# Two normalisation passes of a fused adaLN + Mamba + expert-attention layer move from VectorE to GpSimd

## The chip, the cores and the metric

The kernel runs on all 8 cores of one Trainium2 chip, as one program. Four cores share one of two sequences; each core runs the whole state-space part for its sequence and returns four row tiles of the output. The metric is the device time in microseconds (us) of the slowest core. Lower is better.

Every core has TensorE (PE, matrix products and transposes), VectorE (DVE), ScalarE (ACT) and GpSimd (POOL), and SyncE (SP), which issues the transfers. The engines work from queues of their own and wait for each other on semaphores.

## What is computed

Shortened from the reference; `x` is 2 sequences of 2048 tokens with 256 channels.

```python
h = _layernorm(x) * (1 + ca) + sa                  # subtract the mean, multiply by 1/root
x = x + ga * mamba(h)                              # below
h = _layernorm(x) * (1 + cb) + sb
x = x + gb * experts(h)                            # below

def mamba(x):
    xn = rmsnorm(x);  xm, z = split(xn @ W_in.T)
    u = silu(conv4(xm));  dt, B, C = split(u @ W_x.T);  delta = softplus(dt @ W_dt.T + b)
    for t: state = exp(delta*A) * state + (delta*u) * B;  y = state . C   # 64 states a channel
    return ((y + u*D) * silu(z)) @ W_out.T + x

def experts(x):
    n1 = layernorm(x);  rw = gating(n1)            # weights of 8 experts for each token
    q, k, v = sums over the experts of rw * (n1 @ W);  causal attention;  output experts
    n2 = layernorm(hs);  8 gated feed-forward experts
```

## The kernel before, in words

The 2048 tokens are cut into `CH` = 4 chunks of 512. The scan over tokens is one VectorE instruction, TENSOR_TENSOR_SCAN, for 128 channels of one of the 64 states. So a chunk has 64 *steps* (`NS`), one for each state, and the program counts k = 64 c + n: step n of chunk c. A step consists of

- ScalarE: four ACTIVATEs `dBT` (L1283) and four `dA` (L1294), ahead of the scans;
- TensorE: transposes of `dBT` into the PSUM banks `dBu` (L1001) and, two steps behind, the sum over the states in `yT` (L1015);
- VectorE: four scans (L1673) into one of five state buffers (`out_w`, `first_keys`, `first_values` and two named `hst`), taken in turn;
- GpSimd: a copy of the last column (`hlast`, L1448) and one TENSOR_TENSOR that multiplies the whole state, 128x2048, by C (L1451). TensorE's sum of the step waits for it.

There is buffering for two steps in `dA` and `dBT`, three banks in `dBu` and five states.

Between the steps stands side work, at steps that are written out by hand. While chunk c is scanned, the first half of the layer is done for chunk c + 1 (the *chunk ahead*: its normalisation, products, convolution) and the second half for chunk c - 1 (the *chunk behind*: gate, output product, two layer norms, expert gate, keys and values). `FILL` says at which step TensorE fills a bank with what (`"n"` is the transposed normalised tile, `"g"` the gate logits); names such as `NORM_X`, `NORM_2` and `SQUARE_N` give the step of a piece of work on VectorE or ScalarE. Each engine runs its side work of step n after its part of the step.

A layer norm goes like this: VectorE takes mean and variance of each row (BATCH_NORM_STATS2), ScalarE computes an inverse root (`root_table`), VectorE refines it by three instructions on 128x4 (`root_finish`, L171, L172, L173: TENSOR_TENSOR, then twice SCALAR_TENSOR_TENSOR, each waiting for the one before), and then passes over the four row tiles subtract the mean and multiply by the root. For x of the chunk ahead the passes are `center` (L294, on `xt`); for the second norm of the chunk behind they are in `norm_second` (L1595, from `hs`, which is a view of `hn`, into `nb2`, which is a view of `x1`).

GpSimd's multiplication and VectorE's side work are held apart by *marks*: where `vector_busy(k)` is true, VectorE writes one column (`mark`, MEMSET L1759) after its side work of step k, and GpSimd waits for it (semaphore `s_free`) before its copy and multiplication of step k. Where it is false, GpSimd waits only for the scans of step k. At step 23 of chunks 2 and 3 VectorE also signals, behind `norm_second`, that the keys of an earlier chunk are summed (`combined`, `s_kv`); TensorE's transposes of them (`turn_k`, L981) wait for that.

## Time and profile before

| | us |
|---|---|
| median of 3 runs | 1769.3 (1767.3 to 1771.11) |
| the profiled execution, own time | 1768.38 |
| its span on the slowest core (core 5) | 1766.6 |
| spans of the 8 cores | 1742.0 to 1766.6 |
| PE, DVE, ACT, POOL busy | 1508.6, 1521.7, 1422.0, 1201.9 |
| mean granted TensorE clock, by core | 0.934 to 0.955 |

The span runs from a core's first to its last instruction. Busy time is the sum of an engine's instructions; the records of two that follow each other can overlap a little. The steps fill the time from about 91 us to 1570 us; the rest is set-up, the attention of the last tile and the feed-forward experts. All stretches below are of core 5.

### The profile page before, as it was taken

The numbers are of one execution on the slowest core, as the hardware profiler recorded it, in microseconds if no ns is written. First come the engines' busy times: TensorE is split into PE (matmuls) and PEld (weight loads), VectorE is DVE, ScalarE is ACT, GpSimd is POOL, SyncE is SP. The second block draws the span as 40 slices with busy tenths as digits, with TensorE's granted clock in tenths as the row PEclk, the third lists the DMA queues.
The fourth block names the chain that finished last, engine by engine and source line by source line (L and its number), as shares of the span: only waits on it lengthen the run. The fifth ranks groups of instructions, "written<-read, shape, count | busy, mean of one in ns | idle before, by whom it ended". The sixth has DMA issues, their size and how long they took to land. (4 is left out here: it accounts for less than half of the span.)

```text
span 1766.6 us, 27891 instructions; the slowest of 8 cores (1742.0 to 1766.6 us)
## 1 busy us (share of the span) xinstructions
PE 1508.6 (85%) x10340; PEld 1275.3 (72%) x10340; DVE 1521.7 (86%) x2035; ACT 1422.0 (80%) x2317; POOL 1201.9 (68%) x469
## 2 busy tenths in 40 slices
PE   5779977977798788999898889899987989988988
PEld 3368766767686677788786768788876878876645
DVE  3299998989899999999999998999999999965643
ACT  2599999999898889999897998999988989932121
POOL 1079978889697787888787786798877878830000
PEclk8677898989999999999998998999989999998879
DMA  3325233223632324226643323246322112360400
GB/s 87 98 56 65 49 60 52 90 43 55 161 61 50 53 49 87 68 53 120 102 81 36 76 40 91 53 67 143 78 51 52 54 54 61 72 179 19 154 2 12
DMA packets 78902, 125.17 MB, mean 71 GB/s; under 512 B 5744, under 2 KB 38000, under 8 KB 77232
## 3 DMA queue, kind: packets, MB, share of 16 engines
q1 hardware_dynamic: 78768, 123.40, 34.1%
q8 instruction: 82, 1.34, 0.3%
q14 instruction: 52, 0.43, 0.1%
HBM read 109.23 MB, written 14.16 MB: 70 GB/s over the span
## 5 line engine op out<-in xcount | busy, mean ns | idle before, releaser
L1001 PE MATMUL dBu<-ident,dBT 128*128 128x128 f32 x4096 | 664.0, 287 | 168.5 <-ACT dBT L1283 50.5
L1001 PEld LDWEIGHTS dBu<-ident,dBT 128*128 128x128 f32 x4096 | 484.0, 146 | 313.1 <-DVE hst L1673 69.0
L1283 ACT ACTIVATE dBT<-duT,bT 128x512 f32<-128x512 f32 x1024 | 653.2, 710 | 41.3 <-PE dBu L1001 40.7
L1294 ACT ACTIVATE dA<-delta,a_neg 128x512 f32<-128x512 f32 x1024 | 652.6, 710 | 0.1
L1673 DVE TENSOR_TENSOR_SCAN hst<-dA,hlast,dBu 128x512 f32<-128x512 f32 x408 | 488.9, 1260 | 35.7 <-PE dBu L1001 20.0
L1451 POOL TENSOR_TENSOR hst<-hst,cbc 128x2048 f32<-128x2048 f32 x102 | 464.6, 4555 | 30.9 <-DVE mark L1759 23.2
L1673 DVE TENSOR_TENSOR_SCAN out_w<-dA,hlast,dBu 128x512 f32<-128x512 f32 x208 | 249.7, 1259 | 29.7 <-PE dBu L1001 22.9
L1015 PE MATMUL yT<-ident,hst 128*128 128x128 f32 x1632 | 252.7, 280 | 5.2 <-ACT duT L1240 4.1
L1673 DVE TENSOR_TENSOR_SCAN first_keys<-dA,hlast,dBu 128x512 f32<-128x512 f32 x204 | 245.9, 1261 | 12.0 <-PE dBu L1001 9.1
L1673 DVE TENSOR_TENSOR_SCAN first_values<-dA,hlast,dBu 128x512 f32<-128x512 f32 x204 | 245.0, 1260 | 6.4 <-ACT dA L1294 3.5
L1451 POOL TENSOR_TENSOR first_keys<-first_keys,cbc 128x2048 f32<-128x2048 f32 x51 | 232.2, 4554 | 23.5 <-DVE mark L1759 15.8
L1451 POOL TENSOR_TENSOR first_values<-first_values,cbc 128x2048 f32<-128x2048 f32 x51 | 232.3, 4554 | 16.2 <-DVE mark L1759 12.8
L1451 POOL TENSOR_TENSOR out_w<-out_w,cbc 128x2048 f32<-128x2048 f32 x51 | 232.1, 4550 | 14.6 <-DVE mark L1759 9.9
L1015 PEld LDWEIGHTS yT<-ident,hst 128*128 128x128 f32 x1632 | 198.4, 145 | 5.9 <-issue 4.5
L1015 PE MATMUL yT<-ident,out_w 128*128 128x128 f32 x832 | 129.7, 281 | 0.5 <-DVE out_w L1765 0.5
L1015 PE MATMUL yT<-ident,first_values 128*128 128x128 f32 x816 | 128.0, 281 | 0.5 <-ACT duT L1240 0.5
L1015 PE MATMUL yT<-ident,first_keys 128*128 128x128 f32 x816 | 126.8, 280 | 0.0
L972 PE MATMUL side<-wkv,n1T 128*128 128x256 f32 x408 | 104.7, 387 | 4.8 <-DVE acc L1647 3.6
L1015 PEld LDWEIGHTS yT<-ident,out_w 128*128 128x128 f32 x832 | 102.1, 146 | 0.7 <-DVE out_w L1765 0.7
L1015 PEld LDWEIGHTS yT<-ident,first_values 128*128 128x128 f32 x816 | 100.7, 147 | 0.7 <-issue 0.7
L1015 PEld LDWEIGHTS yT<-ident,first_keys 128*128 128x128 f32 x816 | 99.5, 145 | 0.0
L972 PEld LDWEIGHTS side<-wkv,n1T 128*128 128x128 f32 x408 | 71.9, 193 | 12.9 <-DVE acc L1647 4.2
(304 smaller groups left out, 1279.2 us busy)
## 6 DMA issues: line engine op xcount, KB each, us to landing
cbc<-c_dram SPq DMA_DIRECT2D x128, 512.0 KB, 7.0
wkv<-in_kv SPq DMA_DIRECT2D x32, 256.0 KB, 7.8
win<-in_WinT SPq DMA_DIRECT2D x8, 512.0 KB, 6.8
u_dram<-u SPq DMA_DIRECT2D x4, 1024.0 KB, 10.5
z_dram<-zs SPq DMA_DIRECT2D x4, 1024.0 KB, 11.6
xm<-u_dram SPq DMA_DIRECT2D x4, 1024.0 KB, 12.8
u<-z_dram SPq DMA_DIRECT2D x4, 1024.0 KB, 15.3
wkv<-in_q SPq DMA_DIRECT2D x16, 256.0 KB, 6.5
```

What stands on the lines that cost most here:

```text
L972: last = nc.tensor.matmul(bank[:, e * width:(e + 1) * width], rows, w, start=(k == 0), stop=(k == KC - 1))
L1001: last = nc.tensor.transpose(dst, dBT[q][:, i, cols], ident[:])
L1015: last = nc.tensor.matmul(yT[:, i, m * P:(m + 1) * P], hst[k % HR][:, m, i * P:(i + 1) * P], ident[:], is_transpose=True, start=(n == 0 an ...
L1283: last = nc.scalar.activation(dBT[q][:, i, :], duT[c % 2][:, i, :], ACT.Copy, scale=bT[c % 2][:, i, n:n + 1])
L1294: nc.scalar.activation(dA[k % 2][:, m, :], delta[c % 2][:, m, :], ACT.Exp, scale=a_neg[:, m, n:n + 1]).then_inc(s_dA, 1)
L1451: nc.gpsimd.tensor_tensor(state, state, cbc[g % 2][:, w, :].unsqueeze(1).to_broadcast([P, ND, BANK]), ALU.mult).then_inc(s_hc, 1)
L1673: nc.vector.tensor_tensor_scan(hst[k % HR][:, m, :], dA[k % 2][:, m, :], dBu[at % DR][:], hlast[:, m, n:n + 1], ALU.mult, ALU.add).then_in ...
```

## The change

The passes over x (`center`) and those of the second norm (`second_center`) are issued on GpSimd, behind its multiplication of steps 4 and 23. VectorE does `root_finish` and signals by a new semaphore (`s_root_x`, `s_root_n`). `root_finish` for x comes at step 4 instead of 5; the passes stood at steps 5 and 6. Steps 5 and 6 lose the mark on account of x, and step 23 loses its mark (in chunks 1 to 3 steps 4 to 7 keep theirs for other work). The transposes of the second norm move from steps 25 and 26 to 26 and 27, and the squares of it on ScalarE from 27 to 28. The passes over x of chunk 0 and those of the second norm of chunk 3, which lie outside the steps, stay on VectorE. So GpSimd gets six groups of four passes, at steps 4 of chunks 0 to 2 and at steps 23 of chunks 1 to 3.

```diff
-FILL = {"y": (3, 4, 5, 6), "o": (11, 13, 14, 15), "n": (25, 26), "g": (28, 29),
+FILL = {"y": (3, 4, 5, 6), "o": (11, 13, 14, 15), "n": (26, 27), "g": (28, 29),
...
-STATS_X, ROOT_X, NORM_X, SQUARE_X, RMS, ROOT_RMS, RMS_OUT, SCALE_X = 2, 3, (5, 6), 11, 13, 14, 15, 17
+STATS_X, ROOT_X, NORM_X, SQUARE_X, RMS, ROOT_RMS, RMS_OUT, SCALE_X = 2, 3, 4, 11, 13, 14, 15, 17
...
 STATS_1, PICK_X, ROOT_1, NORM_1, STATS_2, ROOT_2, NORM_2, PICK_H, SQUARE_N, PICK_N = (
-    17, 16, 18, (19, 20), 21, 22, 23, 24, 27, 39)
+    17, 16, 18, (19, 20), 21, 22, 23, 24, 28, 39)
...
-                                                                              *NORM_1, STATS_2, PICK_H, NORM_2, PICK_N,
+                                                                              *NORM_1, STATS_2, PICK_H, PICK_N,
                                                                               *GATE, WEIGHTS}
-                    pre = {STATS_X, *NORM_X, RMS, RMS_OUT, SCALE_X, *CONV, TIMES_U}
+                    pre = {STATS_X, RMS, RMS_OUT, SCALE_X, *CONV, TIMES_U}
...
+                def second_center(engine):
+                    for i in range(TPC):
+                        engine.tensor_scalar(nb2[:, i, :], hs[:, i, :], stat["n2"][:, i, 0:1], root_of["n2"][:, i:i + 1],
+                                             ALU.subtract, ALU.mult).then_inc(s_nb2, 1)
...
+                        c = k // NS
+                        if n == NORM_X and c + 1 < CH:
+                            pool.wait_ge(s_root_x, c + 1)
+                            center(nc.gpsimd, range(TPC))
+                        if n == NORM_2 and c:
+                            pool.wait_ge(s_root_n, c)
+                            pool.wait_ge(s_pick_x, c)
+                            second_center(nc.gpsimd)
...
-                    def norm_x(c, tiles):
-                        if tiles[0] == 0:
-                            root_finish(dve, then, ("x", c))
-                        center(tiles)
+                    def finish_x(c):
+                        root_finish(dve, then, ("x", c))
+                        dve.sem_inc(s_root_x, 1)
...
                             if n == NORM_2:
-                                norm_second(c - 1)
+                                root_finish(dve, then, ("n2", c - 1))
+                                dve.sem_inc(s_root_n, 1)
...
-                            if n in NORM_X:
-                                norm_x(c + 1, (0, 1) if n == NORM_X[0] else (2, 3))
+                            if n == NORM_X:
+                                finish_x(c + 1)
```

GpSimd's queue at step 23 of chunk 1, before, with the semaphores that each row waits for (`z_scan` counts the scans, `z_free` the marks, `z_last` the copies, `z_cb` the loads of C):

```order
L1448 COPY hlast<-first_keys 128x4 [waits z_scan,z_cb1]
L1451 TENSOR_TENSOR first_keys<-first_keys,cbc 128x2048 [waits z_last]
L1448 COPY hlast<-first_values 128x4 [waits z_scan,z_free]
L1451 TENSOR_TENSOR first_values<-first_values,cbc 128x2048 [waits z_last]
L1448 COPY hlast<-hst 128x4 [waits z_scan,z_free,z_cb0]
```

And now:

```order
L1454 COPY hlast<-first_keys 128x4 [waits z_scan,z_cb1]
L1457 TENSOR_TENSOR first_keys<-first_keys,cbc 128x2048 [waits z_last]
L1454 COPY hlast<-first_values 128x4 [waits z_scan]
L1457 TENSOR_TENSOR first_values<-first_values,cbc 128x2048 [waits z_last]
L654 TENSOR_SCALAR x<-hn,stat_n,root 128x256 [waits pick_x,q_root_n]
L654 TENSOR_SCALAR x<-hn,stat_n,root 128x256 x3
L1454 COPY hlast<-hst 128x4 [waits z_scan,z_free,z_cb0]
```

The copy and multiplication of step 23 (`first_values`) no longer wait for a mark, and four passes stand between that multiplication and the one of step 24.

VectorE's queue at the same step, before (the rows of L1673 are the scans):

```order
L1673 SCALAR_TENSOR_TENSOR first_values<-dA,hlast,dBu 128x512 [waits z_dA,z_dBu] x3
L171 TENSOR_TENSOR root_step<-root 128x4 [waits root_out,pick_x]
L172 SCALAR_TENSOR_TENSOR root_step<-root_step,root_arg 128x4 [waits p_v]
L173 SCALAR_TENSOR_TENSOR root<-root_step,root 128x4 [waits p_v]
L1595 TENSOR_SCALAR x<-hn,stat_n,root 128x256 [waits p_v]
L1595 TENSOR_SCALAR x<-hn,stat_n,root 128x256 x3
L1759 MEMSET mark 128x1 [waits q_nb2]
L1673 SCALAR_TENSOR_TENSOR hst<-dA,hlast,dBu 128x512 [waits z_dBu,z_dA,z_last,z_acc]
```

And now:

```order
L1684 SCALAR_TENSOR_TENSOR first_values<-dA,hlast,dBu 128x512 [waits z_dA,z_dBu] x3
L171 TENSOR_TENSOR root_step<-root 128x4 [waits root_out]
L172 SCALAR_TENSOR_TENSOR root_step<-root_step,root_arg 128x4 [waits p_v]
L173 SCALAR_TENSOR_TENSOR root<-root_step,root 128x4 [waits p_v]
L1684 SCALAR_TENSOR_TENSOR hst<-dA,hlast,dBu 128x512 [waits p_v,z_dBu,z_dA,z_last,z_acc]
```

The three small instructions of `root_finish` stay, the four passes and the mark behind them are gone. (`L1684` is the old `L1673`, `L1454` and `L1457` the old `L1448` and `L1451`.)

## Rows read from the trace of the kernel before

**Rows 1.** Busy time in two stretches; columns: stretch, length, busy us (instructions), clock, DMA
```profile
463.00:840.00 377.00, 329.15 (x2428) 283.23 (x2428) 357.31 (x457) 344.65 (x560) 298.84 (x129) 0.98 0.38 72
600.00:660.00 60.00, 51.42 (x388) 42.28 (x387) 59.93 (x70) 55.22 (x91) 49.05 (x23) 1.00 0.26 55
```

**Rows 2.** Timeline, chunk 1, steps 23 and 24; columns: start us, length us, engine, line
```profile
583.29 4.56 POOL L1451 TENSOR_TENSOR first_keys<-first_keys,cbc 128x2048 f32<-128x2048 f32 x1
...
587.49 0.38 DVE L171 TENSOR_TENSOR root_step<-root 128x4 f32<-128x4 f32 x1
...
588.10 0.16 DVE L173 SCALAR_TENSOR_TENSOR root<-root_step,root 128x4 f32<-128x4 f32 x1
588.30 1.38 DVE L1595 TENSOR_SCALAR x<-hn,stat_n,root 128x256 f32<-128x256 f32 x4
...
589.87 0.19 POOL L1448 COPY hlast<-first_values 128x4 f32<-128x4 f32 x1 [2.03 <-DVE mark L1759]
589.89 4.79 DVE L1673 TENSOR_TENSOR_SCAN hst<-dA,hlast,dBu 128x512 f32<-128x512 f32 x4
590.14 4.53 POOL L1451 TENSOR_TENSOR first_values<-first_values,cbc 128x2048 f32<-128x2048 f32 x1
...
596.42 1.28 DVE L1673 TENSOR_TENSOR_SCAN hst<-dA,hlast,dBu 128x512 f32<-128x512 f32 x1
```

**Rows 3.** Timeline, chunk 2, steps 4 and 5
```profile
852.40 4.58 POOL L1451 TENSOR_TENSOR first_values<-first_values,cbc 128x2048 f32<-128x2048 f32 x1
854.48 0.66 DVE L1535 TENSOR_TENSOR u<-u,side 128x512 f32<-128x512 f32 x1
855.06 1.93 DVE L171 TENSOR_TENSOR root_step<-root 128x4 f32<-128x4 f32 x1
```

**Rows 4.** GpSimd's instructions by line; columns: form, busy us, mean ns of one, idle before
```profile
L1451 POOL TENSOR_TENSOR hst<-hst,cbc 128x2048 f32<-128x2048 f32 x102 | 464.6, 4555 | 30.9 <-DVE mark L1759 23.2 <-DVE hst L1673 1.5
...
L367 POOL TENSOR_SCALAR diag_d<-ident,cols 128x128 f32<-128x128 f32 x4 | 2.4, 611 | 2.0 <-DMA cols<-in_cols 2.0
L1436 POOL TENSOR_SCALAR cmask_b<-hst,reach 128x512 bf16<-128x512 f32 x1 | 2.0, 2022 | 0.1
```

**Rows 5.** Timeline, chunk 0, steps 4 to 6
```profile
116.71 4.77 DVE L1673 TENSOR_TENSOR_SCAN out_w<-dA,hlast,dBu 128x512 f32<-128x512 f32 x4
...
117.36 4.55 POOL L1451 TENSOR_TENSOR hst<-hst,cbc 128x2048 f32<-128x2048 f32 x1
...
122.37 0.73 DVE L294 TENSOR_SCALAR xt<-xt,stat_x,root 128x256 f32<-128x256 f32 x2
123.03 1.27 DVE L1673 TENSOR_TENSOR_SCAN first_keys<-dA,hlast,dBu 128x512 f32<-128x512 f32 x1
...
124.36 0.75 PE L1001 MATMUL dBu<-ident,dBT 128*128 128x128 f32 x4 [1.14 <-DVE first_keys L1673]
...
127.06 1.32 ACT L1283 ACTIVATE dBT<-duT,bT 128x512 f32<-128x512 f32 x2
```

**Rows 6.** Timeline, chunk 1, step 10: ScalarE's wait for the turned x
```profile
505.35 0.78 ACT L301 ACTIVATE hn<-side,mod_col 128x512 f32<-128x512 f32 x1 [1.28 <-PE side L298]
```

**Rows 7.** Timeline, chunk 2, step 23
```profile
960.14 4.53 POOL L1451 TENSOR_TENSOR out_w<-out_w,cbc 128x2048 f32<-128x2048 f32 x1
965.37 0.14 DVE L171 TENSOR_TENSOR root_step<-root 128x4 f32<-128x4 f32 x1
```

**Rows 8.** Timeline, chunk 3, step 23
```profile
1333.79 4.54 POOL L1451 TENSOR_TENSOR hst<-hst,cbc 128x2048 f32<-128x2048 f32 x1 [0.29 <-DVE hst L1673]
1338.62 0.16 DVE L173 SCALAR_TENSOR_TENSOR root<-root_step,root 128x4 f32<-128x4 f32 x1
1340.43 0.45 PE L981 MATMUL side<-ident,acc 128*128 128x128 f32 x1 [4.46 <-DVEq L1657]
```

**Rows 9.** Timeline, chunk 1: the squares on ScalarE, the gate logits on TensorE
```profile
610.42 1.06 ACT L1256 ACTIVATE hn<-n1T 128x1024 f32<-128x1024 f32 x1
620.22 0.51 PE L946 MATMUL side<-simn,n1T 128*128 128x8 f32 x4
```

More of the change, by code:

```diff
@@ L290, in adaln_mamba_moe, with center @@
             rms = root[:, root_at["rms"]]
-            def center(tiles):
+            def center(engine, tiles):
                 for i in tiles:
-                    nc.vector.tensor_scalar(xt[:, i, :], xt[:, i, :], stat["x"][:, i, 0:1], root_of["x"][:, i:i + 1],
+                    engine.tensor_scalar(xt[:, i, :], xt[:, i, :], stat["x"][:, i, 0:1], root_of["x"][:, i:i + 1],
                                             ALU.subtract, ALU.mult).then_inc(s_h, 1)
@@ L452, in _ @@
                     root_finish(dve, then, ("x", 0))
-                    center(range(TPC))
+                    center(nc.vector, range(TPC))
                     dve.wait_ge(u_col, 1)
@@ L547, in adaln_mamba_moe @@
                     sem("p_" + n) for n in ("v", "conv", "silu", "sp", "du"))
+                s_root_x, s_root_n = sem("p_root_x"), sem("q_root_n")
                 s_conv0, s_u0, s_sp0 = (sem("first_" + n) for n in ("conv", "u", "sp"))
@@ L1593, in norm_second @@
                         root_finish(dve, then, ("n2", c))
-                        for i in range(TPC):
-                            nc.vector.tensor_scalar(nb2[:, i, :], hs[:, i, :], stat["n2"][:, i, 0:1],
-                                                    root_of["n2"][:, i:i + 1], ALU.subtract, ALU.mult).then_inc(s_nb2, 1)
+                        second_center(nc.vector)
                         dve.wait_ge(s_nb2, (c + 1) * TPC)
```

## Prediction

> **What bounds the kernel now.** I read the busy times by stretch first, then the timelines around the places that the change touches, then GpSimd's instructions by line. In a chunk all engines are near each other [rows 1]: of 377 us VectorE is busy 357.3, ScalarE 344.7, TensorE 329.2, GpSimd 298.8. The reader should see two things there. VectorE leads by little, so work taken from it counts only where it is the one that the others wait for; and GpSimd has room on the whole. Steps 23 to 33 of a middle chunk are such a place: VectorE is busy 59.93 of 60 us there [rows 1]. Chunk 0 is not: around its step 5 ScalarE's instructions follow each other without a wait [rows 5]. One step of four scans takes VectorE 4.7 us to the next instruction (4.79, less a small overlap), one step of GpSimd 4.56 for the multiplication and 0.27 for the copy ahead of it (589.87 to 590.14) [rows 2]. So in steps without side work GpSimd has next to no room, and in steps with it as much as the side work lasts.
>
> **What leaves VectorE.** Passes over x: the next scan starts 0.66 us after each pair (122.37 to 123.03 [rows 5]), so 1.3 us for four. Passes of the second norm: 588.30 to 589.89, 1.6 us with the wait behind them and the mark [rows 2]. Three times each, that is 8.7 us of VectorE's time; in chunk 0 its 1.3 are hidden behind ScalarE and worth nothing.
>
> **What GpSimd gets.** The trace has no pass of 128x256 on GpSimd. Its TENSOR_SCALAR of 128x128 takes 0.611 us and that of 128x512 2.022 [rows 4]; doubled and halved they bound one of 256 columns by 1.22 and 1.01. I take 1.1 us, 4.4 for four. That no row has this form with both scalars from memory leaves the lower rate of the multiplication (4555 ns for 2048 columns, 0.57 for 256) as the far bound.
>
> **The step on which most rests: who holds off whom.** In chunk 2 the first small instruction of the root, two operands in SBUF, 128x4, starts at 855.06 under GpSimd's multiplication (852.40 to 856.98), and ends at 856.99, 1.93 us instead of 0.14 [rows 3, 7]. The one before it, with an operand in PSUM (L1535), is not lengthened. In chunk 1 the same: 0.38 us, ended at 587.87, two hundredths behind the multiplication's end at 587.85 [rows 2]. So VectorE's instructions with two SBUF operands wait until GpSimd's has ended. The longest wait shown is 1.8 us; whether a whole 4.55 us is waited no row shows, and the bounds are 0 and 4.5. I take the whole, since both waits end with GpSimd's instruction and not earlier. The Trainium skill (SBUF — State Buffer, Who interferes with whom) says that a VectorE instruction with two SBUF inputs and a GpSimd instruction that reads SBUF exclude each other for the whole instruction; the two waits agree, and without that rule the stalls below could be as short as 1.8 us and the sum some 8 us lower.
>
> The mark held these two apart: the multiplication of a step began behind the root and the passes. Now the marks of step 23, and of step 4 in chunk 0 (which never had one), don't cover the root. GpSimd's next multiplication starts 0.27 us behind the end of the last one or behind the scans, whichever is later, while the root takes 0.6 us (587.49 or later to 588.26) and its last instruction starts 0.2 to 0.4 us behind that same end. The multiplication gets between them, and the third instruction waits for all of it. Behind it in VectorE's queue stand the next scans.
>
> **The sum, by place.**
> - *Step 23, chunk 1* [rows 2]: GpSimd 583.29 + 4.56 = 587.85; its next multiplication at about 588.07, two us earlier than before, to 592.6. L173 is due at 588.10 and ends at 592.65. Scans 592.7 to 597.4, the pick of h (L1548, L1550), 1.8 us as before (594.6 to 596.42), to 599.2. Before: 596.42. **+2.8 us.** The four passes (592.8 to 597.2) lie under the scans. VectorE is the bound here, so nothing absorbs it.
> - *Step 23, chunk 3* [rows 8]: multiplication ended 1338.33, the root's third instruction due at 1338.62; caught as well. TensorE here waited 4.46 us for the signal behind the passes (L981, 1340.43). The signal moves from 1340.4 to 1343.2: **+2.8**; uncaught it would come at 1338.9, 1.5 earlier.
> - *Step 23, chunk 2* [rows 7]: the scans ended 0.7 us behind the multiplication (964.67), the root runs 965.37 to 965.90, and GpSimd would start at about 965.86, 0.2 for the signal and 0.27 for the copy. That is a margin of 0.1 us. Escaped: scans 1.6 us earlier, but then the three L1550, also with two SBUF operands, meet the four passes one by one: each waits up to one pass, 2.6 us in all, **+1.0**. Caught: +2.8. I take **+1.9**.
> - *Step 4, chunk 0* [rows 5]: the multiplication of step 4 starts at 117.36, the root 116.71 to about 117.6 is caught until 121.9. Scans of step 6 start at 126.9 instead of 123.03. ScalarE's dBT at 127.06 needs the transposes of step 6, done at 125.11 before and 3.9 later now, 129.0; so ScalarE, the bound, loses **+1.8** (0 if uncaught, 3.8 without its lead).
> - *Step 4, chunk 1* [rows 6]: the mark is kept; VectorE wins 1.3 us. ScalarE waits for TensorE at 505.35, so up to 1.3 is passed on. But GpSimd is behind by 4.4 us less some 0.7 in each step with side work, and TensorE's sums wait for it. Between 0 and 1.3; I take **-0.5**.
> - *Step 4, chunk 2* [rows 3]: the root moves ahead of the late multiplication and saves its 1.8 us beside the 1.3: up to -3.1, again less what GpSimd's lag gives TensorE. **-2.3.**
> - *Logits and squares*: the gate logits keep their step. The squares stood 9.8 us ahead of them (610.42 to 620.22 [rows 9]); one step later leaves some 4. **0**, and as long as that cover stands. The transposes one step later have the same room.
>
> Together 2.8 + 2.8 + 1.9 + 1.8 - 0.5 - 2.3 = **+6.5 us**. The profiled execution took 1768.4, so 1774.9; it stands 0.9 below the median of the runs, and I say **1775**. Less than 0.2%, 3.5 us, can't be told from no change here.
>
> **The rivals.**
> 1. *The small instructions slip through* (the lock is not asked for, or GpSimd's copy and semaphore take longer). For it: chunk 2 would by 0.1 us. Against it: the waits in [rows 2, 3]. Then chunk 0 gives 0, step 23 gives +1.0, +1.0 and -0.5 (its signal 1.5 earlier), with -0.5 and -2.3: -1.3, **1767.5**, no change.
> 2. *VectorE's relief wins.* The same, and a pass on GpSimd takes no longer than on VectorE, 1.38 / 4 or some 0.4 us [rows 2]. The passes fit into the slack, and the six places give 0, -1.3, -3.1, -0.8, -0.8, -1.5: -7.5, **1761**. It decides below some 0.7 us for a pass. The Trainium skill (GPSIMD Engine Reference, Engine selection) puts one-input work on GpSimd at roughly line rate, which would be this rival; the 0.611 us for 128 columns [rows 4] speaks against it.
> 3. *GpSimd becomes the bound.* If a pass takes 2 us or more, four take 8, more than the 4.7 us of scans that hide them at step 23 and than the lag that TensorE bears at step 4; some 3 us more at each of six places: **1793**. Against it: both rows of its kind are below.
>
> **Chances.** The forecast 0.56; rival 1 0.18; rival 2 0.10; rival 3 0.06; the rest, 0.10, is a mixture (one or two roots caught), half of it on either side of +0.2%. Faster by over 0.2%: rival 2 and a third of rival 1, 0.16. Slower by over 0.2%: the forecast, rival 3 and some of the rest, less a part of the forecast whose catches are absorbed, 0.59. The remainder, 0.25, is the same. The range: with the catches whole and no gain at step 4, 1768.4 + 2.8 * 3 + 3.8 = 1780.6; below, it takes in rival 1 and the near half of what lies between it and rival 2: 1764 to 1781.
>
> **What would show it.** L173 or L172 of some 4.5 us at step 23 of chunks 1 and 3 and at step 4 of chunk 0, each ended with a multiplication of GpSimd; TensorE's wait at L981 in chunk 3 near 7 us instead of 4.46; the L171 of 1.93 us gone; a TENSOR_SCALAR on GpSimd of 1.0 to 1.2 us; scans in chunk 0 from 4 us late. Wrong it would be if all L171 to L173 stay at 0.14 to 0.5 us, or if the passes take half of what I say.

## The result, and the profile after

| | before | after |
|---|---|---|
| executions compared, us | 1767.0 to 1771.1 (6) | 1775.9, 1776.7, 1781.7, 1784.9 |
| ratio | | **1.0067**, 95% interval 1.0040 to 1.0094 |
| the profiled execution, own time | 1768.4 | 1784.9 |
| its span | 1766.6 (core 5) | 1783.1 (core 2) |

The changed kernel is slower by 0.67%, 11.9 us, where +6.5 was predicted (1775, range 1764 to 1781). By the ratio it is at 1781, at the upper edge of the range; the median of all its six executions is 1783.3, with two in it in which the cores of a die had a lower clock and which the ratio leaves out. Measured again on another occasion the ratio was 1.0063 (1.0038 to 1.0088).

First the page of the profile after (busy us, share of the span, instructions), and the spans of two of its cores. I read core 5 again where I can, since all rows of before are of that core.

```profile
PE 1508.1 (85%) x10340; PEld 1278.1 (72%) x10340; DVE 1528.3 (86%) x2006; ACT 1421.7 (80%) x2317; POOL 1230.3 (69%) x493
```
```profile
core 2: 1783.1 us, clock 0.937
...
core 5: 1777.5 us, clock 0.940
```

GpSimd is busy 28.4 us more than in the profile before, about 24 passes of 1.2. VectorE gave 24 passes away and is still busy 6.6 us *more* (1521.7 before): something in its queue has become longer. The page after is of core 2 and the one before of core 5; core 5 against itself gives 28.0 and 7.9 us. GpSimd's passes by line, on core 5 (busy us, mean ns of one, idle before):

```profile
L294 POOL TENSOR_SCALAR xt<-xt,stat_x,root 128x256 f32<-128x256 f32 x12 | 14.5, 1221 | 0.2 <-DVEq L1489 0.2
L654 POOL TENSOR_SCALAR x<-hn,stat_n,root 128x256 f32<-128x256 f32 x12 | 14.5, 1220 | 0.7 <-DVEq L1708 0.7
```

1.22 us each, against 0.41 for the same pass on VectorE. Where VectorE lost time, the timeline of core 5 shows; first chunk 0, steps 3 to 5, which answer to [rows 5]:

```profile
117.27 4.51 POOL L1457 TENSOR_TENSOR hst<-hst,cbc 128x2048 f32<-128x2048 f32 x1
117.30 4.50 DVE L173 SCALAR_TENSOR_TENSOR root<-root_step,root 128x4 f32<-128x4 f32 x1
121.97 4.83 POOL L294 TENSOR_SCALAR xt<-xt,stat_x,root 128x256 f32<-128x256 f32 x4 [0.19 <-DVEq L1489]
122.05 4.80 DVE L1684 TENSOR_TENSOR_SCAN out_w<-dA,hlast,dBu 128x512 f32<-128x512 f32 x4 [0.24 <-DVE root L173]
```

An instruction on 512 numbers takes 4.50 us. It started 0.03 us behind the multiplication and ended with it. Chunk 1, step 23, core 5, answering to [rows 2]:

```profile
591.88 0.37 DVE L171 TENSOR_TENSOR root_step<-root 128x4 f32<-128x4 f32 x1
592.28 0.16 DVE L172 SCALAR_TENSOR_TENSOR root_step<-root_step,root_arg 128x4 f32<-128x4 f32 x1
592.44 4.51 POOL L1457 TENSOR_TENSOR first_values<-first_values,cbc 128x2048 f32<-128x2048 f32 x1
592.48 4.50 DVE L173 SCALAR_TENSOR_TENSOR root<-root_step,root 128x4 f32<-128x4 f32 x1
597.14 4.83 POOL L654 TENSOR_SCALAR x<-hn,stat_n,root 128x256 f32<-128x256 f32 x4 [0.18 <-DVEq L1708]
597.29 4.80 DVE L1684 TENSOR_TENSOR_SCAN hst<-dA,hlast,dBu 128x512 f32<-128x512 f32 x4 [0.31 <-ACT dA L1300]
```

And step 23 of chunks 2 and 3, core 5, with TensorE's wait for the signal (L987 is the old L981), answering to [rows 7, 8]:

```profile
975.04 4.51 POOL L1457 TENSOR_TENSOR first_keys<-first_keys,cbc 128x2048 f32<-128x2048 f32 x1
975.07 4.49 DVE L173 SCALAR_TENSOR_TENSOR root<-root_step,root 128x4 f32<-128x4 f32 x1
...
1350.55 4.50 POOL L1457 TENSOR_TENSOR out_w<-out_w,cbc 128x2048 f32<-128x2048 f32 x1
1350.56 4.50 DVE L172 SCALAR_TENSOR_TENSOR root_step<-root_step,root_arg 128x4 f32<-128x4 f32 x1
1355.57 0.45 PE L987 MATMUL side<-ident,acc 128*128 128x128 f32 x1 [6.63 <-DVEq L1668]
```

So the root is caught at all four places on core 5, and TensorE's wait in chunk 3 is 6.63 us where it was 4.46. It is caught on all eight cores in chunk 0 and at step 23 of chunk 3, on seven at step 23 of chunk 1 and on six in chunk 2. Core 2 shows a thing that I had not foreseen. At step 23 of chunk 1 its root slipped ahead of the multiplication, and then, at step 25:

```profile
596.47 4.99 POOL L654 TENSOR_SCALAR x<-hn,stat_n,root 128x256 f32<-128x256 f32 x4
601.40 0.19 POOL L1454 COPY hlast<-hst 128x4 f32<-128x4 f32 x1
601.68 4.55 POOL L1457 TENSOR_TENSOR hst<-hst,cbc 128x2048 f32<-128x2048 f32 x1
603.79 3.18 DVE L1524 TENSOR_SCALAR u<-xm,cols 128x512 f32<-128x512 f32 x2
```

The four passes made GpSimd late; its next multiplication lies where VectorE begins the convolution, and L1524, 1.09 us for two in the kernel before, takes 3.18: the multiplication ends at 606.23, and the two are over at 606.97. What a catch costs and what lateness costs must be told apart.

### The profile page after: what moved, and what is told of

Its sections match the earlier page's. It is cut to its first block and busy times, and to the rows that moved or that the text cites. A ratio compares the mean times of both kernels' runs of the same rounds, so it can differ in the third digit from the quotient of the medians.

```text
span 1783.1 us, 27888 instructions; the slowest of 8 cores (1758.4 to 1783.1 us)
## 1 busy us (share of the span) xinstructions
PE 1508.1 (85%) x10340; PEld 1278.1 (72%) x10340; DVE 1528.3 (86%) x2006; ACT 1421.7 (80%) x2317; POOL 1230.3 (69%) x493
## 5 line engine op out<-in xcount | busy, mean ns | idle before, releaser
L1684 DVE TENSOR_TENSOR_SCAN hst<-dA,hlast,dBu 128x512 f32<-128x512 f32 x408 | 488.6, 1259 | 33.4 <-PE dBu L1007 16.6
L1457 POOL TENSOR_TENSOR hst<-hst,cbc 128x2048 f32<-128x2048 f32 x102 | 464.7, 4556 | 31.4 <-DVE mark L1771 23.7
L1684 DVE TENSOR_TENSOR_SCAN out_w<-dA,hlast,dBu 128x512 f32<-128x512 f32 x208 | 249.3, 1258 | 28.6 <-PE dBu L1007 22.1
L1684 DVE TENSOR_TENSOR_SCAN first_keys<-dA,hlast,dBu 128x512 f32<-128x512 f32 x204 | 245.8, 1260 | 10.1 <-PE dBu L1007 7.0
L1684 DVE TENSOR_TENSOR_SCAN first_values<-dA,hlast,dBu 128x512 f32<-128x512 f32 x204 | 245.2, 1260 | 8.3 <-PE dBu L1007 4.1
L1457 POOL TENSOR_TENSOR first_keys<-first_keys,cbc 128x2048 f32<-128x2048 f32 x51 | 232.1, 4552 | 19.8 <-DVE mark L1771 15.0
L1457 POOL TENSOR_TENSOR first_values<-first_values,cbc 128x2048 f32<-128x2048 f32 x51 | 232.2, 4553 | 17.3 <-DVE mark L1771 13.6
L1457 POOL TENSOR_TENSOR out_w<-out_w,cbc 128x2048 f32<-128x2048 f32 x51 | 232.1, 4551 | 11.8 <-DVE mark L1771 7.7
## 6 DMA issues: line engine op xcount, KB each, us to landing
u_dram<-u SPq DMA_DIRECT2D x4, 1024.0 KB, 10.7
```

Source lines behind the costliest of these rows:

```text
L1457: nc.gpsimd.tensor_tensor(state, state, cbc[g % 2][:, w, :].unsqueeze(1).to_broadcast([P, ND, BANK]), ALU.mult).then_inc(s_hc, 1)
L1684: nc.vector.tensor_tensor_scan(hst[k % HR][:, m, :], dA[k % 2][:, m, :], dBu[at % DR][:], hlast[:, m, n:n + 1], ALU.mult, ALU.add).then_in ...
```

## The measure for the experiments

A ratio with an interval of 0.2 to 0.3% can't split 10 us into parts. The trace can: the start of each of GpSimd's 255 multiplications gives the length of every step, and for most steps the lengths agree to 0.1 us between executions. The table has the difference to the kernel before (mean of two traces of it) as a mean over the 8 cores, in us, worked out from those starts. *Clock* is steps 40 and 41 of chunks 1 and 2, *transfer* step 3 of chunks 1 to 3; both are told of below.

| kernel | ratio, 95% interval | chunk 0 | c1 steps 4-14 | c2 steps 4-11 | c1 steps 22-26 | c2 steps 22-26 | c3 steps 22-29 | clock | transfer | others | first to last multiplication |
|---|---|---|---|---|---|---|---|---|---|---|---|
| before, second trace | 1.0008 (0.9981-1.0035) | +0.1 | 0.0 | 0.0 | 0.0 | 0.0 | 0.0 | -0.1 | -0.1 | -0.1 | -0.1 |
| after | 1.0067 (1.0040-1.0094) | +2.9 | -0.1 | -0.7 | +2.8 | +2.5 | +2.8 | -0.5 | +2.6 | -1.7 | +10.7 |
| after, second trace | 1.0063 (1.0038-1.0088) | +2.5 | -0.2 | -0.9 | +2.7 | +2.5 | +2.3 | -0.3 | +1.4 | -1.3 | +8.8 |
| n_only | 1.0046 (1.0017-1.0075) | -0.5 | 0.0 | 0.0 | +2.5 | +2.3 | +1.4 | +0.6 | +2.2 | -1.6 | +6.9 |
| x_only | 1.0026 (1.0007-1.0044) | +2.9 | -0.3 | -0.7 | 0.0 | +0.5 | -0.2 | +0.5 | +1.5 | -0.5 | +3.9 |
| marks_back | 1.0010 (0.9990-1.0031) | +0.4 | -0.2 | -0.7 | +1.9 | +1.6 | -3.7 | +1.9 | +2.4 | -0.9 | +2.9 |
| x_marked (cores 0, 1, 4 to 7) | 1.0014 (0.9995-1.0032) | +0.2 | -0.4 | -0.7 | +0.2 | +0.1 | -0.3 | -0.3 | +2.2 | +0.7 | +1.8 |
| marks_off | 1.0102 (1.0069-1.0134) | +1.9 | -0.1 | +0.1 | +4.2 | +4.2 | +4.0 | +2.8 | +1.7 | +3.2 | +22.1 |
| n_split | 1.0043 (1.0015-1.0071) | -0.5 | -0.1 | 0.0 | +1.4 | +1.4 | -3.6 | +3.2 | +5.1 | -0.1 | +6.8 |
| spread | 1.0019 (0.9999-1.0038) | +2.4 | +1.0 | -1.5 | +1.3 | +1.2 | -3.1 | +2.4 | +3.5 | +2.1 | +9.2 |
| shift_only | 0.9995 (0.9972-1.0018) | -1.3 | 0.0 | 0.0 | +0.1 | 0.0 | -1.6 | -0.7 | +1.4 | -0.1 | -2.1 |
| last_only | 1.0020 (1.0001-1.0039) | -0.6 | -0.1 | +0.1 | +0.2 | +0.2 | -3.6 | +2.2 | +3.0 | 0.0 | +1.4 |
| last_early | 1.0008 (0.9987-1.0029) | -0.8 | 0.0 | +0.1 | +0.1 | +0.1 | -2.2 | +0.9 | +1.1 | +1.1 | +0.5 |

The four columns of chunks 1 and 2 are sharp: where a kernel leaves a place alone they read -0.1 to +0.5. The others are not. Chunk 0 reads -0.5 to -1.3 in the kernels that leave it alone: in both traces of the kernel before some cores had a lower granted clock there (0.90 to 0.92 from 95 to 440 us, against 0.95 to 0.97 on the rest). Clock reads -0.7 to +3.2 in kernels with no change at steps 40 and 41, and transfer +1.1 to +5.1 in every kernel but the one before. The column of chunk 3 holds clock too. In the changed kernel five cores had 0.93 at its steps 22 to 29, as most cores of the kernel before, and took 49.3 to 49.5 us; cores 5 to 7 had 0.84 to 0.87 and took 51.6 to 53.1. The mean before is 47.8. In the second trace it is cores 5 and 6 that are longer (53).

## The experiments

**marks_back: the marks again.**

```diff
-*NORM_1, STATS_2, PICK_H, PICK_N,
+*NORM_1, STATS_2, PICK_H, NORM_2, PICK_N,
...
-pre = {STATS_X, RMS, RMS_OUT, SCALE_X, *CONV, TIMES_U}
+pre = {STATS_X, NORM_X, RMS, RMS_OUT, SCALE_X, *CONV, TIMES_U}
```

> The changed kernel with the marks of step 23 and of step 4 back, now behind the root (VectorE marks, then GpSimd multiplies, then runs its four passes). Nothing else differs. Theory A (the catch): all of the loss is the root's small instructions that wait some 4.5 us under a multiplication which the mark no longer holds back. Then L172 and L173 stay below 0.6 us, and the time falls back to about that of the kernel before or under it: ratio 0.998 to 1.000, step stretch (first to last multiplication, mean of the 8 cores) near 1459 instead of 1470. Theory B (no room on GpSimd): four passes of 1.22 us, 4.9 in all, put GpSimd a whole step late wherever they stand, and later VectorE instructions under its late multiplications are held instead. Then chunk 0 recovers (+3.1 to about 0), but each step-23 place recovers only 1 of its 2.6 us: ratio 1.002 to 1.004, stretch 1464 to 1466, and a TENSOR_SCALAR of the convolution at steps 24 to 26 is still seen at 2 us or more. I expect B for step 23 and A for chunk 0: ratio 1.003.

Measured: 1.0010, no longer to be told from before. Chunk 0 falls from about +2.7 to +0.4, and no root is caught. In chunks 1 and 2 only 0.8 to 0.9 of step 23's 2.5 to 2.8 comes back, as theory B said, for the reason that it named. Core 5, chunk 1, steps 23 to 25:

```profile
594.07 5.01 POOL L654 TENSOR_SCALAR x<-hn,stat_n,root 128x256 f32<-128x256 f32 x4
594.40 1.88 DVE L1563 SCALAR_TENSOR_TENSOR row_own<-hn,own,row_own 128x256 f32<-128x256 f32 x3
599.31 4.55 POOL L1457 TENSOR_TENSOR hst<-hst,cbc 128x2048 f32<-128x2048 f32 x1
600.92 3.67 DVE L1524 TENSOR_SCALAR u<-xm,cols 128x512 f32<-128x512 f32 x2
```

L1524 is held by the late multiplication until 603.86 and is over at 604.59, 2.6 us longer than before. The surprise is chunk 3: -3.7 where the changed kernel has +2.3 to +2.8. There no convolution runs behind step 23, so lateness costs nothing, and TensorE's signal no longer stands behind VectorE's passes. Putting the mark back takes some 6 us off that chunk's mean, and 5 against the cores of the changed kernel that had a granted clock of 0.93 there.

**n_only and x_only: each move alone.** n_only has x as before (passes on VectorE at steps 5 and 6, marked) and keeps the later transposes; x_only has the second norm as before, its transposes too. The first line of n_only's edit:

```diff
-STATS_X, ROOT_X, NORM_X, SQUARE_X, RMS, ROOT_RMS, RMS_OUT, SCALE_X = 2, 3, 4, 11, 13, 14, 15, 17
+STATS_X, ROOT_X, NORM_X, SQUARE_X, RMS, ROOT_RMS, RMS_OUT, SCALE_X = 2, 3, (5, 6), 11, 13, 14, 15, 17
```

> Only the four passes of the second norm are on GpSimd (step 23 without its mark); the passes over x stand on VectorE at steps 5 and 6 with their marks, as before the change. If the losses add by place, as the starts of the multiplications of the two kernels say (step 23: +2.7, +2.4, +2.6; step 4: +3.1, +0.9, +0.2), this has the three of step 23 alone: 7.7 us, ratio 1.0044, stretch 1467. By my sum on record it would be 7.5. If the two kinds depend on each other (GpSimd's lag of step 4 lasting until step 23), it would be less than 6. If the loss were the fall of the clock on more cores and not the placement, it would be about 1.000.

> Only the four passes over x are on GpSimd (behind the multiplication of step 4, unmarked in chunk 0); the second norm is on VectorE at step 23 with its mark, as before. If the losses add by place: +3.1 in chunk 0, +0.9 in chunk 1 and +0.2 in chunk 2, 4.2 us, ratio 1.0024, stretch 1463.6; L172 or L173 of 4.5 us once a core, in chunk 0. By my sum on record it is 1.8 - 0.5 - 2.3 = -1.0, ratio 0.9994. The measurement tells these two apart. With n_only this should add up to the changed kernel's 1.0067.

Measured: 1.0046 and 1.0026, together 1.0072 where the whole change has 1.0067. The losses add within these intervals, and by place the columns repeat the changed kernel's but for chunk 3: n_only has +1.4 there on all its cores alike, which is what the changed kernel has on its cores at 0.93 (+1.5). My sum for x alone (-1.0) is refuted: x_only is slower than before, by the interval too.

**marks_off: no work moved, only the marks gone** (the kernel before, the opposite edit to marks_back).

> The kernel before, all passes on VectorE, with nothing changed but that the marks of step 23 and of steps 5 and 6 on account of x are gone (in chunks 1 to 3 steps 5 and 6 keep theirs for other work). Theory A: the mark alone is worth the loss. GpSimd's multiplication then slips between the root and the passes: L172 or L173 of 4.5 us at step 23, and behind it four passes of 0.4 us that are free; each caught place +3 us or somewhat more (the passes now come behind the multiplication too, 1.6 us on VectorE's path), so +6 to +10 us in all, ratio 1.0035 to 1.006. Theory B: without passes on GpSimd nothing is late, the multiplication comes at most once under the root, and the ratio is below 1.002. Which one of the small instructions is caught tells by how much the multiplication comes behind the scans' end.

Measured: 1.0102, above my upper figure. Its interval overlaps the changed kernel's, but from first to last multiplication it is 11 us longer; 14.4 of its 22.1 us are in the columns of the places, the rest in clock, transfer and others. Core 5, chunk 1, step 23:

```profile
591.13 4.51 POOL L1451 TENSOR_TENSOR first_values<-first_values,cbc 128x2048 f32<-128x2048 f32 x1
591.17 4.50 DVE L173 SCALAR_TENSOR_TENSOR root<-root_step,root 128x4 f32<-128x4 f32 x1
595.70 1.38 DVE L1595 TENSOR_SCALAR x<-hn,stat_n,root 128x256 f32<-128x256 f32 x4
```

The same catch, with VectorE's passes behind it: +4.2, +4.2 and +4.0 at the three places. In chunks 1 and 2 that is 1.4 and 1.7 more than in the changed kernel, near the 1.38 us of VectorE's four passes; in chunk 3 the two also differ by the later transposes and the clock. So beside an unmarked root the move of the passes is worth some 1.5 us a place. What the mark is worth depends on where the passes stand: dropping it costs 4 us a place with the passes on VectorE, and 0.9 in chunks 1 and 2 with the passes on GpSimd, since there their lateness costs most of it already.

**x_marked: x alone, marked.**

> As x_only (only the passes over x on GpSimd, behind the multiplication of step 4), with the mark at step 4 of chunk 0 too, so that the multiplication comes behind the root. If the loss of x_only (ratio 1.0026, stretch +3.7) is the one catch in chunk 0, that loss is gone: L172 and L173 below 0.6 us on every core, steps 0 to 16 some 3 us shorter than in x_only, ratio 0.9995 to 1.0010. If it is GpSimd's lag behind the passes (TensorE waits for its multiplications at steps 5 to 10), the ratio stays above 1.0015. I expect the first, 1.0005: the gain of 1.3 us of VectorE in chunks 1 and 2 is taken by the lag.

Measured: 1.0014 (0.9995 to 1.0032), not told apart from 1.000 nor from x_only's 1.0026. No L172 or L173 is long. Chunk 0 is +1.4 as a mean, but the granted clock of cores 2 and 3 was lower in that trace; the other six have +0.2, where x_only has +2.9. The catch in chunk 0 was the loss of x. Of VectorE's relief 1.0 us is left on these six, in chunks 1 and 2 together, as in x_only.

**n_split and spread: no four passes in one piece.** n_split: second norm only, marked, two passes behind the multiplication of step 23 and two behind that of step 24. spread: the same, and x one pass at each of steps 4 to 7.

```diff
 if n == NORM_2 and c:
...
-    second_center(nc.gpsimd)
+    second_center(nc.gpsimd, (0, 1))
+if n == NORM_2 + 1 and c:
+    second_center(nc.gpsimd, (2, 3))
```

> Only the passes of the second norm on GpSimd, the mark of step 23 kept, and the four passes split: two behind the multiplication of step 23 and two behind that of step 24. Each pair of 2.45 us meets a step in which GpSimd waited 1.97 to 2.03 us for VectorE's mark in the kernel before, so it should be late by about half a microsecond at step 25 instead of 2.4. Theory B (lag): with the marks back and four passes in one piece the first pass of the convolution (L1524) at step 25 took 3.67 us for two instead of 1.09 in chunks 1 and 2, and the places around step 23 lost 1.8 and 1.5 us and gained 2.1 in chunk 3, where no convolution runs. Split, L1524 should be near 1.1 to 1.5 us, the three places -1, -1 and -2, ratio 0.997 to 0.999, stretch near 1456. If instead the loss in chunks 1 and 2 is TensorE's or the bank's wait for the later transposes, splitting doesn't help, and the places stay at +1.5.

> Both moved, with the marks of steps 4 and 23, and no four passes in one piece: the passes over x one behind each multiplication of steps 4 to 7, those of the second norm two behind step 23 and two behind step 24. By theory B the relief of VectorE (1.6 us at each step 23, 1.3 at steps 5 and 6) shows where GpSimd isn't made late: the places around step 23 as in n_split (-1, -1, -2), chunk 1 and 2 around step 4 -1 each, chunk 0 near 0 (ScalarE is its bound). Ratio 0.996 to 0.999, stretch 1453 to 1457: faster than the kernel before by 3 us or more. By theory A alone (the catch was everything) it is the same as marks_back, 1.001.

Measured: 1.0043 and 1.0019. The expectations missed. n_split, core 5, chunk 1, steps 24 to 26:

```profile
599.90 1.29 DVE L1524 TENSOR_SCALAR u<-xm,cols 128x512 f32<-128x512 f32 x2
603.55 4.54 POOL L1457 TENSOR_TENSOR hst<-hst,cbc 128x2048 f32<-128x2048 f32 x1
605.83 3.47 DVE L1527 SCALAR_TENSOR_TENSOR u<-xm,cols,u 128x512 f32<-128x512 f32 x2
```

L1524 is nearly free (1.29 where it was 1.09), as expected, but the catch has moved on: L1527 takes 3.47 us instead of 1.49. The mark of step 24 was written at 601.14; copy and multiplication would have followed in 0.4 us, at 601.5, and came at 603.55, 2.0 us late. I had counted the idle time ahead of the multiplications of steps 23 and 24 (2.03 and 1.97), but a pass stands *behind* its multiplication, and the second pair had only the 0.83 us ahead of step 25. The catch costs 1.98. In marks_back the same holds: due at 596.7, come at 599.31, 2.6 late, and L1524 2.6 longer. In the kernel before, the multiplication of step 24 ends at 601.47, 0.34 us after L1511, the first instruction of the convolution, has begun (601.13). Nothing is left there to absorb lateness. The places fell from +1.9 and +1.6 to +1.4 and +1.4, not to -1. Spread gains in chunk 2 around step 4 (-1.5) and loses in chunk 1 (+1.0) and chunk 0 (+2.4); why it loses there is open.

**last_only, shift_only, last_early: the part that pays.** last_only moves the second norm in chunk 3 alone, marked. shift_only is the kernel before with the transposes and squares one step later. last_early is last_only without that shift.

```diff
-if n == NORM_2 and c:
-    pool.wait_ge(s_root_n, c)
+if n == NORM_2 and c == CH - 1:
+    pool.wait_ge(s_root_n, 1)
```

The shift against the kernel before:

```diff
-FILL = {"y": (3, 4, 5, 6), "o": (11, 13, 14, 15), "n": (25, 26), "g": (28, 29),
+FILL = {"y": (3, 4, 5, 6), "o": (11, 13, 14, 15), "n": (26, 27), "g": (28, 29),
...
-    17, 16, 18, (19, 20), 21, 22, 23, 24, 27, 39)
+    17, 16, 18, (19, 20), 21, 22, 23, 24, 28, 39)
```

> Everything on VectorE as before the change, but for the four passes of the second norm at step 23 of the last chunk, which run on GpSimd behind the marked multiplication. In that chunk no convolution runs behind step 23, and the signal for TensorE (L981) no longer stands behind VectorE's passes. With the marks back the last chunk, from multiplication 192 to 254, was 3.1 us shorter than in the kernel before (2.9 when the passes were split), while chunks 1 and 2 paid 1.8 and 1.5 around step 23. If that reading is right, chunks 1 and 2 are as before around step 23 (within 0.3 us), the last chunk is 3 us shorter, and the ratio is 0.997 to 0.9995: the only part of the change that pays. The rival: what the last chunk gains is given back by the clock or by the transfer that TensorE waits for at step 3, which differ from run to run by as much; then the ratio is 0.999 to 1.001 and only the step lengths show the gain.

> The kernel before with the third part of the change alone: the transposes of the second norm at steps 26 and 27 instead of 25 and 26, its squares on ScalarE at step 28 instead of 27. No pass moves, no mark changes. On record this part costs nothing (0 us): steps 22 to 29 as before within 0.2 us. But last_only, which in chunks 1 and 2 differs from the kernel before by this shift alone, showed the clock's fall at step 40 of chunk 1 on four cores where the two traces of the kernel before show it on one. If the shift is what moves the fall, it falls on 3 or more cores here too, steps 40 and 41 of chunk 1 are 1 us or more longer (mean of the cores), ratio 1.000 to 1.0015. If not, 1 core, ratio 1.000.

> As last_only (the passes of the second norm on GpSimd in the last chunk alone, behind the marked multiplication), with the transposes and squares at their steps of before (25, 26 and 27). In the last chunk the transposes at step 25 need all four passes, which are done some 4.9 us behind the multiplication of step 23. If the shift brought the falls of the clock in chunk 1, they are back to one core, and the gain of the last chunk (3.6 us in steps 22 to 29 with last_only) reaches the end: ratio 0.997 to 0.9995. If TensorE now waits for the passes at step 25 of the last chunk, steps 22 to 29 gain 1 to 2 us instead of 3.6. The rival is that the differences of clock and transfer are chance, and the ratio is 1.000 to 1.002 as for last_only.

Measured: 1.0020, 0.9995 and 1.0008. In chunk 3 they are -3.6, -1.6 and -2.2 us. These means can't be split into a part of the shift and a part of the move, because the clock differs. In last_early four cores had a granted clock of 1.00 at these steps and took 43.7 us, 4.1 less than the mean before; the other four had 0.86 to 0.91 and took 46.2 to 48.8. In last_only it was 0.92 to 1.00 and 43.2 to 44.7 us, in shift_only 0.96 to 0.99 and 44.4 to 46.0 on six cores and 0.89 and 48.6 on two. So the move with its mark goes with 4.1 us less there without the shift, and with 4.6 less with it (43.2 at 1.00); the shift alone, which I had put at 0, goes with 2.4 less on its six cores. How much of each is the clock, which was 0.90 to 0.93 there in the first trace of the kernel before, is open. TensorE's wait for the signal, core 5 of last_only (4.46 before, 6.63 after):

```profile
1337.24 0.30 PE L987 MATMUL side<-ident,acc 128*128 128x128 f32 x1 [2.65 <-DVEq L1666]
```

But the gain doesn't reach the end: in last_only clock and transfer have +5.2 us. None of the kernels is measurably faster than the one before, and last_only is slower by the lower end of its interval (1.0001).

**before_again and after_again: what differs without a change.**

> The kernel before, unchanged, for a second trace and for the size of what differs without a change. The ratio is 1.000. Step lengths within 0.1 us of the first trace at steps 4 to 9 and 22 to 26 in every chunk. At step 3 of chunks 1 to 3 TensorE waits for a transfer of x, 0 to 3 us more or less by core and run; at steps 40 and 41 the granted clock falls or doesn't, 5 us a fall. In the first trace it fell on one core of eight in chunk 1 and on all eight in chunk 2. If that is bound to the kernel's timing, the second trace shows the same (at most 2 cores in chunk 1, at least 6 in chunk 2); if it is chance, 3 to 6 cores in each.

> The changed kernel, unchanged, beside last_only and the kernel before. The ratio is within 1.005 to 1.009. In the first trace the clock fell at step 40 of chunk 1 on five cores and at step 40 of chunk 2 on one: 1.8 us more and 3.7 us less than the kernel before. If that is bound to the kernel's timing the second trace shows the same within one or two cores, and the clock gives back some 2 of the loss; if it is chance, the two differ by several cores.

Measured: 1.0008 and 1.0063. The sharp columns repeat. The clock falls on the same number of cores in both traces of before (chunk 1: 1 and 1, though core 7 first and core 4 then; chunk 2: 8 and 8), and on a different number in those of after (chunk 1: 5 and 4; chunk 2: 1 and 3). What falls is this: at step 40 TensorE has been idle for 1.8 us and then runs 32 products. Core 0 of before and core 0 of n_split (start, length, idle before):

```profile
687.69 3.79 PE L884 MATMUL side<-wx,u 128*128 128x64 f32 x32 [1.81 <-DVE acc L1647]
```
```profile
692.41 6.30 PE L890 MATMUL side<-wx,u 128*128 128x64 f32 x32 [1.82 <-DVE acc L1658]
```

And the windows of 2 us around the latter (busy us by engine, then the granted clock, DMA share, GB/s):

```profile
690.00:692.00 2.00, 0.59 (x6) 0.35 (x4) 1.75 (x8) 2.00 (x5) 0.00 (x0) 1.00 0.83 345
...
694.00:696.00 2.00, 2.00 (x12) 2.00 (x11) 1.90 (x2) 0.00 (x0) 2.00 (x1) 0.50 0.98 68
```

The same pause and the same work, once at 2.4 GHz throughout and once with a fall to 1.2 as they begin. Steps 40 and 41 are 4.9 us longer where it falls (8.45 + 6.77 against 5.52 + 4.78 on core 0). That it is bound to a kernel's timing the repeated counts suggest; but last_early, which differs from the kernel before in chunk 3 only, has it on 3 cores of chunk 1, so chance has a part, and what decides is open. The other spot is step 3, where TensorE waits for a transfer of x. Core 0 of n_split, chunk 2:

```profile
856.49 0.44 PE L916 MATMUL side<-ident,duT 128*128 128x128 f32 x1 [9.43 <-DMA x<-in_x]
```

That step was 5.4 to 8.4 us long on the cores of before, and 13.4 here. The changed kernel shows +2.6 and +1.4 over the three such steps; but last_only has +3.0 and n_split +5.1. How much of it belongs to the change is not settled.

## Why the prediction was right, and where it was wrong

**The catch was right.** VectorE's small instructions wait for the whole of GpSimd's multiplication: 4.50 us. All of it was taken, and that was right (the other end of the bounds, 0, gives 1767.1 by the terms of rival 1, where the prediction wrote 1767.5). The multiplication starts 0.01 to 0.05 us ahead of the held instruction, as the timing of copy and signal had said. The prediction says that no row shows a whole wait; that holds for core 5, but the same trace shows one on core 0, at step 4 of chunk 1:

```profile
469.77 4.52 POOL L1451 TENSOR_TENSOR hst<-hst,cbc 128x2048 f32<-128x2048 f32 x1
469.78 4.53 DVE L173 SCALAR_TENSOR_TENSOR root<-root_step,root 128x4 f32<-128x4 f32 x1
```

There the wait for a load of C had put the multiplication under the root. The size of the catch could have been read instead of argued.

**Step 23** was right in total, in part by luck: predicted +2.8, +1.9 and +2.8, together 7.5; measured (mean of two traces) +2.75, +2.5 and +2.55, together 7.8. In chunk 2 I had taken the middle between caught and escaped; of 16 roots (8 cores, two traces) 12 were caught there, and 13 in chunk 1. Where the root was caught, steps 22 to 26 took 34.6 us in chunk 1 and 34.7 in chunk 2, where it escaped 33.2 to 33.5, against means of 31.6 and 31.9 before: about +2.9 for a catch, as predicted, and +1.7 for an escape, where I had +1.0. In chunk 3 the cores at 0.93 have +1.5 and not +2.8; the lower clock of three cores in one trace and two in the other, which was not in the sum, made up the rest of the mean.

For chunks 1 and 2 the way was in part another. I had written that the four passes "lie under the scans" and cost nothing. They do lie there, but they make GpSimd late by more than 2 us, and where the root escaped, L1524 was caught instead; marks_back shows that this would have cost 1.6 to 1.9 by itself.

**The term of step 4 was wrong, in size and in sign.** Predicted 1.8 - 0.5 - 2.3 = -1.0; x_only measured 2.9 - 0.3 - 0.7 = +1.9 in these columns, and its ratio is above 1. Two pieces of it failed:
- *Chunk 0*, +1.8: it measured +2.5 to +2.9, and the first trace is +3.4 against n_only (351.5 and 348.0 us), whose chunk 0 is that of the kernel before at a granted clock of 0.95 to 0.96. I had given ScalarE 2 us of lead that would absorb part of the 3.8 of the catch; it absorbed 0.4 to 1.3.
- *Chunk 2*, -2.3: it measured -0.7 to -0.9. The root did move ahead of the multiplication (L171 of 1.93 us is gone), and VectorE gave up its passes. What failed is the worth of the held L171. In the first trace of before it was held for 1.4 to 2.5 us on cores 2 to 5 and not on the others, and steps 4 to 11 took 44.4 us on those four and 44.8 on the others; in the second trace the three cores with a hold over 1 us took 44.4 too, the others 44.4 to 44.8. So the hold was not what set the pace, and its 1.8 could not be won. Of the 1.3 of the passes some 0.5 were lost, where I had 0.8 for GpSimd's lag; spread, with one pass a step, has -1.5 at this place on all cores alike. The lag itself, core 5, chunk 1, from step 4 on:

```profile
485.36 4.84 POOL L294 TENSOR_SCALAR xt<-xt,stat_x,root 128x256 f32<-128x256 f32 x4
490.14 0.20 POOL L1454 COPY hlast<-hst 128x4 f32<-128x4 f32 x1
490.42 4.53 POOL L1457 TENSOR_TENSOR hst<-hst,cbc 128x2048 f32<-128x2048 f32 x1
494.89 0.20 POOL L1454 COPY hlast<-out_w 128x4 f32<-128x4 f32 x1
...
523.80 4.55 POOL L1457 TENSOR_TENSOR first_keys<-first_keys,cbc 128x2048 f32<-128x2048 f32 x1
```
```profile
495.01 1.12 PE L1021 MATMUL yT<-ident,hst 128*128 128x128 f32 x4 [2.97 <-POOL hst L1457]
```

Eight multiplications follow each other without a pause to speak of: 490.42 to 523.80 is 33.4 us for seven intervals, 4.77 each. GpSimd is the bound of those steps, and TensorE waits for it 2.97 us. That is rival 3's mechanism at these steps, with passes of 1.22 us and not of 2: it doesn't need the price that I gave as its point, since a step with no side work has hardly any room for even one pass.

**Who is held.** I had said that VectorE's instructions with two SBUF operands wait. L1524 has one SBUF tensor and is held as well. The Trainium skill (SBUF — State Buffer, Who interferes with whom) has both cases: beside two inputs it lists tensor_scalar among the operations that can take the shared pair in a mode of two ports. The rows of the kernel before agree with such a mode: L1511, TENSOR_SCALAR, 128x512, takes 564 ns and L1595, 128x256, 409, so 256 more columns cost 155 ns; for SCALAR_TENSOR_TENSOR (L1514 and L1550, 783 and 485 ns) they cost 298. I had applied only the half of the rule that my two rows showed. With the other half L1511 would have stood in the sum as the next to be caught.

**The price of a pass** was 1.22 us, the upper of the bounds by its own kind of row (1.01 to 1.22), where 1.1 was taken; that is half a microsecond for four, and part of the lateness. Rival 2 (a pass at VectorE's rate) is refuted by it. Rival 1 is refuted by the 4.50 us rows. In its working I priced an escaped root in chunk 2 at 2.6 us, because the three L1563 would wait for a pass each. They lengthened by 0.35 together (1.88 against 1.53 in marks_back), so that was far too dear.

**The later transposes** were put at 0. In the kernel before alone they give 1.6 us back in chunk 3 (2.4 on the six cores at 0.96 to 0.99); how much of that is in the changed kernel, beside the catch, no run shows.

**What the sum leaves out.** By the columns the change costs +2.7, -0.15, -0.8, +2.75, +2.5 and +2.55, 9.6 us from first to last multiplication; clock, transfer and the rest bring the two traces to 10.7 and 8.8, and the slowest core to 11.9 and 11.1 us by the ratios. Part of that is the low clock of the kernel before in chunk 0 and the lower clock of some cores in chunk 3. The 3.1 us between 6.5 and 9.6 are step 4's (2.8) and step 23's in chunk 2 (0.6), less 0.3 in chunks 1 and 3.

## What to carry to other kernels

The longest case of a wait may stand on another core of the same trace: look at all of them before you bound it. A wait in a row is worth removing only if the places with it are longer than those without. A mark that seems to guard the work that moves away may guard the work that stays: list what stands behind each wait before you drop it. An engine that must keep step has as room only the idle time ahead of its next instruction, here 0.7 to 2 us and often nothing, and not its idle share of a chunk (21% here). Where two engines exclude each other, lateness of the one with long instructions can be paid by whatever small instruction the other has next; in n_split moving two passes only changed which.

## What the runs showed of the hardware

- A VectorE SCALAR_TENSOR_TENSOR on 128x4 that starts 0.01 to 0.05 us behind a GpSimd TENSOR_TENSOR of 128x2048 lasts 4.48 to 4.53 us. On core 2 a TENSOR_SCALAR of 128x4 (`root_arg`, L157), 0.17 us otherwise, was held too:

```profile
524.44 4.56 POOL L1457 TENSOR_TENSOR first_keys<-first_keys,cbc 128x2048 f32<-128x2048 f32 x1
...
527.01 2.02 DVE L157 TENSOR_SCALAR root_arg<-ssq 128x4 f32<-128x4 f32 x1
```

- Under GpSimd's TENSOR_SCALAR passes VectorE's SCALAR_TENSOR_TENSOR of 128x256 with two SBUF operands are hardly held: 1.88 us for three instead of 1.53, and the four passes take 5.01 instead of 4.83. Neither waits for a whole instruction of the other: the rule of the Trainium skill that the prediction drew on (whole instruction) fits the multiplication and not these passes, and the measurement decides.
- VectorE's TENSOR_SCALAR of 128x512 with one SBUF tensor (L1524) is held under that multiplication too: 3.22 us for the first of two in marks_back, 0.55 otherwise.
- GpSimd's TENSOR_SCALAR of 128x256 with both scalars from memory takes 1.22 us, three times VectorE's 0.41.
- TensorE's clock fell from 2.4 to 1.2 GHz behind a pause of 1.8 us on some cores and not on others, with the same work ahead of it: 6.30 us against 3.79 for 32 products.
